# Layer 3 of a graph network: transposes in place of identity products, no column copies, and the dst product in two halves of PE

## The chip, the cores and the metric

The kernel runs on one core of a Trainium2 chip. The metric is the device time of one execution in microseconds (us). Engines are named as in the profile: PE (matmul; PEld is its weight load), DVE, ACT, POOL, SP. A name such as PEq or SPq is the queue of that engine.

## What is computed

Four graph layers work on 12,500 nodes of 96 features and 212,500 edges, which are sorted by their destination node (dst). Each layer gathers node rows by the edges' source (src), makes a message for each edge, sums the messages by dst, and puts a small two-layer network over the nodes; a residual and a layer norm follow. All is f32.

```python
# layer 0: msg = relu(x[src] + edge_attr_32 @ We + be)
# layer 1: msg = gelu(x @ W_pre + b_pre)[src] * edge_attr_96
# layer 2: msg = x[src]
# layer 3:
e = jnp.concatenate([h[src], h[dst]], axis=-1)
e = jax.nn.relu(e @ Wm1 + bm1) @ Wm2 + bm2
e = e * edge_attr_96
m = jax.ops.segment_sum(e, dst, num_segments=n)
z = jnp.concatenate([h, m], axis=-1)
h_new = jax.nn.relu(z @ Wu1 + bu1) @ Wu2 + bu2
# after each layer: x = layernorm(x + layer(x))
```

In layer 3 `concatenate([h[src], h[dst]]) @ Wm1` is computed as a sum: the table stage behind layer 2 multiplies every node once by the upper half of Wm1 (table `tab_a3`) and once by the lower half (`tab_b3`), so that an edge needs `tab_a3[src] + tab_b3[dst]`.

## The kernel before

**Tiling.** The edges are padded to 416 groups of 512. A group is 128 partitions by J = 4 edges. Sixteen groups are a lap; there are 26 laps (25 chunks of nodes and one more). The dst of a group lie within a window of WIN = 64 nodes, found from the sorted list at the start; where that did not hold, a general path (not run here) would be taken.

**Order of the work.** It is written out by hand with semaphores; there is no planner. Each engine runs its own loop over the groups. POOL issues four indirect DMAs a group (`gather`, L519), one for each j, into one of eight slots of `gat`; a slot is free again when the window sum of the group eight before is added (layers 0 to 2) or when PE has read it (layer 3: `pre_ready`). SP loads indices, edge attributes and, in layer 3, for each group the dst row list into `drow` (L423) and 64 rows of `tab_b3` into `bwin` (L426), each row list repeated on 64 partitions. DVE builds a 0/1 matrix `hot` (L983) that tells to which node of the window each edge goes; PE multiplies the messages by it (`window_sums`, L589), and DVE adds the result to the window in the aggregate (L994). The aggregate and x^T live in SBUF, feature by node, in `nodes_a` and `nodes_b`.

**Copied columns.** The last group of each lap gathers only two of its four j. The other 256 rows are taken from x^T in SBUF: ACT copies 256 single columns into `cols` (L836) over thirteen groups, 64 register loads of four node numbers each, from a short list that SP loads (L380). PE turns them into rows (L646) in layers 0 to 2; in layer 3 it multiplies them by Wm1a (L674).

**Layer 3, one group g.** DVE compares `drow` with the window's node numbers: `hotT`, 64 nodes by 512 edges (L1135). In its step PE does, in this order:

- for g-1: the dst product, `bwin` (64 rows) by `hotT`, 512 columns, into one bank (L686, or L671 in the last group of a lap), and onto it, for each j, the gathered rows multiplied by the identity matrix (L688; L678 there). Each f32 product is two instructions in the trace. Then `pre_ready`;
- for g-2: the edge product of `hid` and Wm2 (L596), behind ACT's ReLU, which reads the bank and writes `hid` (L868). The banks alternate between 4 and 5;
- for g-3: the window sums (L589), behind DVE's product with the attributes (L1143);
- in six steps of a lap, the stages of one chunk of nodes: two products with Wu1 (L614, L615), one with Wu2 (L621), and transposes (L626).

**The table stages** behind layers 0 and 2 go over the 25 chunks: two sets of transposes (L749, L760; each f32 transpose is one instruction) and a product (L596 behind layer 0, L779 behind layer 2).

**The start.** ACT issues the load of all of x^T (L786), SP the first indices (L371), the two dst lists (L396, L397) and the weights. DVE finds the windows (L927 to L954) and sends `prep_done`, on which the loops wait; x^T is copied into the aggregate, half by ACT (L856) and half by DVE (L1108).

Of the kernel before, what the change touches and what calls it, by code (L numbers as in the profile page):

```python
# [5 lines left out]
F32 = mybir.dt.float32  # L6
I32 = mybir.dt.int32
ALU = mybir.AluOpType
ACT = mybir.ActivationFunctionType
# [121 lines left out]
def build(nc, a, n_nodes, n_groups):  # L131
# [10 lines left out]
    with ExitStack() as ctx:  # L142
# [22 lines left out]
        bwin = sb("bwin", [WIN, ROWSLOTS, D])  # L165
# [3 lines left out]
        hotT = sb("hotT", [WIN, 2, GE])  # L169
# [8 lines left out]
        part = sb("part", [P, 1])  # L178
        chunk0 = sb("chunk0", [P, NCH])
# [44 lines left out]
        ps = [ctx.enter_context(nc.psum_tensor(f"ps{i}", [P, 512], F32)) for i in range(8)]  # L224
# [112 lines left out]
        def copied(g):  # L337

            return g.slot(LAP) == LAP - 1

        def gat_slot(g):
            return SLOTS if copied(g) else g.slot(SLOTS)
# [5 lines left out]
        def gathered_value(g, l):  # L348

            if copied(g):  # L350
                return lap_value(g, l, 16 * (J - COPIED))
            if g.slot(SLOTS) == SLOTS - 1:
                return lap_value(g, l, 16 * J)
            return slot_value(g, l, 16 * J)
# [8 lines left out]
        def _(sp):  # L363
# [54 lines left out]
            def load_rows(g):  # L418
# [24 lines left out]
            for l in range(4):  # L443
                with sp.If(general == 0):

                    sp_lag = SLOTS + 3
                    for g, c, stage in laps(sp, NCH, LAP, sp_lag):
# [5 lines left out]
                        if g.slot(LAP) == 4 and g.within(G):  # L453
                            load_list(l, g)
# [42 lines left out]
        def _(pool):  # L497
# [26 lines left out]
            def gather_group(l, table, g, early=False):  # L524
                q = gat_slot(g)
                if copied(g) and COPIED == J:
                    return
# [7 lines left out]
                gather(table, q, g.slot(LAP), gathered[q], COPIED if copied(g) else 0)  # L535
# [45 lines left out]
        def _(pe):  # L581
# [71 lines left out]
            for l in range(4):  # L653
                lag = [1, 0, 0, 3][l]
                with pe.If(general == 0):
                    for s, c, stage in laps(pe, NCH, LAP, lag):
# [7 lines left out]
                        if l == 3 and g.within(G) and copied(g):  # L664
                            b, rs = g.slot(2), g.slot(ROWSLOTS)
                            wait_copied(l, g)
                            if COPIED == J:
                                pe.matmul(ps[4 + b][0:D, :], wt("Wm1a"), cols[0:D, :],
                                          start=True, stop=False).then_inc(cols_used, 1)
                            pe.wait_ge(hotT_ready, g.value(1, 1))  # L670
                            mm = pe.matmul(ps[4 + b][0:D, :], bwin[:, rs, :], hotT[:, b, :],  # L671
                                           start=COPIED < J, stop=COPIED == J)
                            if COPIED < J:
                                pe.matmul(ps[4 + b][0:D, 0:COPIED * P], wt("Wm1a"), cols[0:D, :],  # L674
                                          start=False, stop=False).then_inc(cols_used, 1)
                                pe.wait_ge(gathered[SLOTS], gathered_value(g, l))
                                for j in range(COPIED, J):
                                    mm = pe.matmul(ps[4 + b][0:D, j * P:(j + 1) * P],  # L678
                                                   gat[:, SLOTS, j * D:(j + 1) * D], ident[:, :],
                                                   start=False, stop=(j == J - 1))  # L680
                            mm.then_inc(pre_ready, 1)
# [586 lines left out]
```

## Time and profile before

| | before |
|---|---|
| median of 3 runs | 9018.33 us (8847.55 to 9106.2) |
| profiled execution | 8857.71 us, span 8855.8 us, mean granted clock 0.907 |
| PE busy | 5592.6 us, 63% |
| PEld busy | 4442.9 us, 50% |
| DVE busy | 2253.4 us, 25% |
| ACT busy | 4139.9 us, 47% |
| POOL busy | 6293.4 us, 71% |
| the chain that ended last | POOL 52%, PE 23%, issue 19% |

The page of the profile divides the span into 40 slices and gives each engine's busy share in tenths. Matmuls are pipelined, and their ends are modelled: where a row gives four or eight matmuls in one, the time from its start to the start of the next row tells more than its duration. "PEclk" is the granted share of PE's clock; TensorE has two levels, 1.2 GHz (0.5) and 2.4 GHz (1.0). The page prints 9 in PEclk up to slice 32, 5 to 8 behind it. An idle time is written as "idle before <-releaser". The start of a layer can be found by the table that it gathers from: in_x, tab_h, tab_x and tab_a for layers 0 to 3.

### The profile page before, as it was taken

What the parts mean: (1) busy time and instruction counts of PE and PEld (TensorE: products, weight loads), DVE (VectorE), ACT (ScalarE), POOL (GpSimd) and SP (SyncE); (2) the same over time, 40 slices, a digit from 0 to 9 for tenths busy, and PEclk for the clock granted to TensorE, in tenths of its full rate; (3) what the DMA queues carried; (4) which work ended last, traced back from release to release, by engine and by line L of the source; (5) the groups of instructions that cost most, each with busy time, mean ns of one, the idle gap of its engine ahead of it and who ended that gap; (6) DMA issues with size and microseconds to landing.
All of it is one profiled execution on the core that took longest, in us unless ns stands there. A gap on an engine that the chain in (4) does not pass through costs nothing.

```text
span 8855.8 us, 164932 instructions
## 1 busy us (share of the span) xinstructions
PE 5592.6 (63%) x25938; PEld 4442.9 (50%) x25938; DVE 2253.4 (25%) x6702; ACT 4139.9 (47%) x28115; POOL 6293.4 (71%) x6565
## 2 busy tenths in 40 slices
PE   6777777777333333333333333333599999999999
PEld 5666666666233333333223333323477777777666
DVE  2222222224222222222111111111423222223333
ACT  4555555555354444444444444444445343335454
POOL 7777777775777777777677777777567555556776
PEclk9999999999999999999999999999957555558787
DMA  3222222221233333333111111111234332224343
GB/s 84 53 53 54 54 53 54 53 53 57 78 80 81 81 80 81 81 81 81 44 41 40 40 40 40 40 40 40 70 99 112 85 86 81 82 82 110 103 113 95
DMA packets 477338, 614.65 MB, mean 69 GB/s; under 512 B 210328, under 2 KB 332953, under 8 KB 476441
## 3 DMA queue, kind: packets, MB, share of 16 engines
q0 software_dynamic: 206336, 317.34, 15.2%
q1 hardware_dynamic: 270193, 286.46, 10.9%
q10 hardware_dynamic: 112, 4.92, 0.2%
q14 instruction: 670, 5.49, 0.2%
q8 instruction: 27, 0.44, 0.0%
HBM read 583.57 MB, written 24.58 MB: 69 GB/s over the span
## 4 chain that ended last, share of the span: by engine, by line
POOL 52%; PE 23%; issue 19%; DMA 2%; ACT 1%; DVE 1%; POOLq 1%; ACTq 1%; DVEq 0%; SPq 0%
POOL gat L519 52%; PE ps L596 6%; PE ps L688 6%; PE ps L686 5%; PE ps L589 4%; ACT cols L836 1%; DMA gat<-tab_h,idx 1%; ACTq L831 0%; PE ps L749 0%; PE ps L621 0%; PE ps L614 0%; POOLq L533 0%; DMA drow<-in_dst_cols 0%; PE ps L615 0%; DVE st L1002 0%
## 5 line engine op out<-in xcount | busy, mean ns | idle before, releaser
L589 PE MATMUL ps<-hot,msg 128*96 128x64 f32 x9984 | 1744.1, 350 | 1277.7 <-DVE msg L1128 993.3
L589 PEld LDWEIGHTS ps<-hot,msg 128*96 128x96 f32 x9984 | 1594.0, 259 | 1484.5 <-issue 1123.4
L519 POOL DMA_INDIRECT gat<-tab_a,idx x1612 | 1549.2, 961 | 860.6 <-issue 436.9
L836 ACT ACTIVATE cols<-nodes_b 96x1 f32 x13312 | 1650.9, 194 | 776.3 <-issue 718.2
L836 ACT ACTIVATE cols<-nodes_a 96x1 f32 x13312 | 1665.6, 194 | 710.7 <-issue 698.7
L519 POOL DMA_INDIRECT gat<-tab_h,idx x1612 | 1600.5, 993 | 501.4 <-issue 482.4
L519 POOL DMA_INDIRECT gat<-in_x,idx x1612 | 1552.5, 963 | 508.7 <-issue 490.3
L519 POOL DMA_INDIRECT gat<-tab_x,idx x1612 | 1526.3, 947 | 514.3 <-issue 490.3
L589 PE MATMUL ps<-hot,gat 128*96 128x64 f32 x3328 | 634.7, 372 | 1158.6 <-DMA gat<-tab_x,idx 1156.2
L589 PEld LDWEIGHTS ps<-hot,gat 128*96 128x96 f32 x3328 | 568.8, 275 | 1252.7 <-issue 1126.8
L596 PE MATMUL ps<-w,attr 33*128 33x96 f32 x3328 | 840.0, 431 | 52.8 <-issue 52.8
L596 PEld LDWEIGHTS ps<-w,attr 33*128 33x128 f32 x3328 | 740.1, 325 | 135.0 <-issue 89.2
L688 PEld LDWEIGHTS ps<-ident,gat 128*96 128x96 f32 x3120 | 520.3, 227 | 472.6 <-issue 472.6
L983 DVE TENSOR_TENSOR hot<-iota,rel 128x256 f32<-128x256 f32 x1664 | 703.9, 423 | 27.0 <-issue 16.2
L596 PE MATMUL ps<-w,hid 97*128 97x96 f32 x3528 | 672.8, 356 | 44.1 <-ACT hid L868 43.9
L596 PEld LDWEIGHTS ps<-w,hid 97*128 97x128 f32 x3528 | 649.2, 274 | 51.9 <-ACT hid L868 51.4
L994 DVE TENSOR_TENSOR nodes_a<-nodes_a,ps 96x64 f32 x832 | 181.5, 218 | 1879.6 <-PE ps L589 1867.6
L868 ACT ACTIVATE hid<-ps,w 96x512 f32<-96x512 f32 x416 | 282.0, 678 | 785.8 <-PE ps L688 625.6
L686 PE MATMUL ps<-hotT,bwin 64*96 64x512 f32 x780 | 625.9, 895 | 26.2 <-DVE hotT L1135 13.4
L688 PE MATMUL ps<-ident,gat 128*96 128x128 f32 x3120 | 633.5, 368 | 0.0
L1143 DVE TENSOR_TENSOR msg<-ps,attr 128x384 f32<-128x384 f32 x416 | 231.8, 557 | 1398.5 <-PE ps L596 1386.6
L1128 DVE TENSOR_TENSOR msg<-gat,attr 128x384 f32<-128x384 f32 x416 | 236.8, 569 | 1328.8 <-DMA gat<-tab_h,idx 1328.8
(115 smaller groups left out, 3011.7 us busy)
## 6 DMA issues: line engine op xcount, KB each, us to landing
attr<-in_attr SPq DMA_DIRECT2D x832, 192.0 KB
drow<-in_dst_rows SPq DMA_DIRECT2D x416, 128.0 KB
attr<-in_attr0T SPq DMA_DIRECT2D x416, 64.0 KB
gat<-in_x,idx POOLq DMA_INDIRECT x1612
gat<-tab_h,idx POOLq DMA_INDIRECT x1612
gat<-tab_x,idx POOLq DMA_INDIRECT x1612
gat<-tab_a,idx POOLq DMA_INDIRECT x1612
bwin<-tab_b SPq DMA_DIRECT2D x416, 24.0 KB
```

The source lines that it names most:

```text
L519: pool.indirect_dma_start(out=gat[:, to, j * D:(j + 1) * D], out_offset=None, in_=table, in_offset=bass.IndirectOffsetOnAxis(ap=idx[:, ind ...
L589: mm = pe.matmul(ps[b][0:D, 0:WIN], lhs[:, j * D:(j + 1) * D], hot[:, g.slot(4), j * WIN:(j + 1) * WIN], start=(j == 0), stop=(j == J - 1))
L596: mm = pe.matmul(ps[bank][:, j * D:(j + 1) * D], lhs[:, j * P:(j + 1) * P], weights, start=True, stop=True)
L686: pe.matmul(ps[4 + b][0:D, :], bwin[:, rs, :], hotT[:, b, :], start=True, stop=False)
L688: mm = pe.matmul(ps[4 + b][0:D, j * P:(j + 1) * P], gat[:, g.slot(SLOTS), j * D:(j + 1) * D], ident[:, :], start=False, stop=(j == J - 1))
L836: ins = act.activation(cols[0:D, column(place):column(place) + 1], XT[l][:, bass.ds(node, 1)], ACT.Identity)
L868: act.activation(hid[0:D, b, :], ps[4 + b][0:D, :], ACT.Relu, bias=wt("bm1")).then_inc(hid_ready, 1)
L983: dve.tensor_tensor(hot[:, g.slot(4), :].rearrange("p (j w) -> p j w", j=J), iota[:, 0:WIN].unsqueeze(1).to_broadcast([P, J, WIN]), rel[:, ...
L994: dve.tensor_tensor(window, window, ps[g.slot(2)][0:D, 0:WIN], ALU.add).then_inc(window_added, 1)
L1128: dve.tensor_tensor(msg[:, b, :], gat[:, to, :], attr[:, q, 0:J * D], ALU.mult).then_inc(msg_ready, 1)
L1143: dve.tensor_tensor(msg[:, b, :], ps[2 + b][:, 0:J * D], attr[:, q, 0:J * D], ALU.mult).then_inc(msg_ready, 1)
```

## The change

Layer 3 no longer copies columns: all 416 groups gather four times, the last of a lap into the ordinary slot, and ACT, DVE and SP drop the copies and the list there. The gathered rows are put onto the dst product by transposes (`is_transpose=True`) in place of products with the identity. The dst product is split by edges: edges of j 0 and 1 by partitions 0 to 63 into bank 4, edges of j 2 and 3 by partitions 64 to 127 into bank 5. So `bwin` holds the 64 rows twice, `drow` and `hotT` hold one half of the edges on each half of the partitions, SP issues two DMAs for each, and `first_bc` is lowered by 64 on the upper partitions. One group now fills both banks, so PE waits for the ReLU of the group before (`hid_ready`) ahead of each dst product, and the ReLU reads two banks. Outside layer 3, ACT issues the load of x^T only when both dst lists have landed, and the copy of x^T into the aggregate is split into fifths, two for ACT and three for DVE.

```diff
-        bwin = sb("bwin", [WIN, ROWSLOTS, D])
+        bwin = sb("bwin", [2 * WIN, ROWSLOTS, D])
-        hotT = sb("hotT", [WIN, 2, GE])
+        hotT = sb("hotT", [2 * WIN, 2, GE // 2])
...
+        pre = ctx.enter_context(nc.psum_tensor("pre", [P, 2, 512], F32))
+        ps += [pre[:, 0, :], pre[:, 1, :]]
...
-        def copied(g):
-            return g.slot(LAP) == LAP - 1
+        def copied(g, l):
+            return l < 3 and g.slot(LAP) == LAP - 1
...
                 sp.wait_ge(pre_ready, g.value(1, SLOTS - ROWSLOTS + 1))
-                sp.dma_start(drow[0:WIN, rs, :], a["dst_rows"][bass.ds(g.value(), 1), :].to_broadcast([WIN, GE])
-                             ).then_inc(row_loaded[rs], 16)
+                for h in range(2):
+                    sp.dma_start(drow[h * WIN:(h + 1) * WIN, rs, 0:GE // 2],
+                                 a["dst_rows"][bass.ds(g.value(), 1), h * (GE // 2):(h + 1) * (GE // 2)]
+                                 .to_broadcast([WIN, GE // 2])).then_inc(row_loaded[rs], 16)
                 first = sp.value_load(first_i[0:1, bass.ds(g.value(), 1)], min_val=0, max_val=N)
-                sp.dma_start(bwin[:, rs, :], tab_b3[bass.ds(first, WIN), :]).then_inc(row_loaded[rs], 16)
+                for h in range(2):
+                    sp.dma_start(bwin[h * WIN:(h + 1) * WIN, rs, :], tab_b3[bass.ds(first, WIN), :]
+                                 ).then_inc(row_loaded[rs], 16)
...
-                        if g.slot(LAP) == 4 and g.within(G):
+                        if l < 3 and g.slot(LAP) == 4 and g.within(G):
                             load_list(l, g)
...
                         g = s.back(1)
-                        if l == 3 and g.within(G) and copied(g):
...
-                        elif l == 3 and g.within(G):
-                            b, rs = g.slot(2), g.slot(ROWSLOTS)
+                        if l == 3 and g.within(G):
+                            b, rs = g.slot(2), g.slot(ROWSLOTS)
+                            if g.back(1).within(G):
+                                pe.wait_ge(hid_ready, g.value())
                             pe.wait_ge(gathered[g.slot(SLOTS)], gathered_value(g, l))
                             pe.wait_ge(hotT_ready, g.value(1, 1))
-                            pe.matmul(ps[4 + b][0:D, :], bwin[:, rs, :], hotT[:, b, :], start=True, stop=False)
+                            for h in range(2):
+                                half = slice(h * WIN, (h + 1) * WIN)
+                                pe.matmul(pre[0:D, h, 0:GE // 2], bwin[half, rs, :], hotT[half, b, :],
+                                          start=True, stop=False)
                             for j in range(J):
-                                mm = pe.matmul(ps[4 + b][0:D, j * P:(j + 1) * P],
+                                mm = pe.matmul(pre[0:D, j // 2, j % 2 * P:(j % 2 + 1) * P],
                                                gat[:, g.slot(SLOTS), j * D:(j + 1) * D], ident[:, :],
-                                               start=False, stop=(j == J - 1))
+                                               start=False, stop=(j % 2 == 1), is_transpose=True)
                             mm.then_inc(pre_ready, 1)
...
+            act.wait_ge(dst_loaded, 32)
             act.dma_start(nodes_a[:, 0:NP], a["xT"]).then_inc(x_loaded, 16)
...
-                        at = slice(piece * (NP // 4), (piece + 1) * (NP // 4))
+                        at = slice(piece * (NP // 5), (piece + 1) * (NP // 5))
...
-                            act.activation(hid[0:D, b, :], ps[4 + b][0:D, :], ACT.Relu,
-                                           bias=wt("bm1")).then_inc(hid_ready, 1)
+                            act.activation(hid[0:D, b, :].rearrange("d (h e) -> d h e", h=2), pre[0:D, :, 0:GE // 2],
+                                           ACT.Relu, bias=wt("bm1")).then_inc(hid_ready, 1)
...
-                        if g.within(G):
+                        if l < 3 and g.within(G):
                             copy_columns(l, g)
...
-            link(dve.tensor_scalar(first_bc[:, :], first_bc[:, :], part[:, 0:1], None, ALU.add))
+            link(dve.tensor_scalar(fold[:, :], part[:, :], WIN - 0.5, -float(WIN), ALU.is_gt, ALU.mult))
+            link(dve.tensor_scalar(first_bc[:, :], first_bc[:, :], part[:, 0:1], fold[:, 0:1], ALU.add, ALU.add))
...
-                                dve.tensor_scalar(hotT[:, b, :], drow[0:WIN, rs, :],
-                                                  first_bc[0:WIN, bass.ds(s.value(), 1)], None,
+                                dve.tensor_scalar(hotT[:, b, :], drow[:, rs, 0:GE // 2],
+                                                  first_bc[:, bass.ds(s.value(), 1)], None,
                                                   ALU.is_equal).then_inc(hotT_ready, 1)
```

## Rows read from the trace of the kernel before

**Rows 1.** The page, part 2: busy tenths of PE and POOL in 40 slices.

```profile
PE   6777777777333333333333333333599999999999
...
POOL 7777777775777777777677777777567555556776
```

**Rows 2.** Line 519, gathers of layers 1 and 2: ns min/median/max, first and last start us.

```profile
L519 POOL DMA_INDIRECT gat<-tab_h,idx x1612: 940/944/1420, 2176.6 to 4266.8; - x180
L519 POOL DMA_INDIRECT gat<-tab_x,idx x1612: 940/944/2633, 4291.5 to 6307.8; - x180
```

**Rows 3.** Table of stretches: PE, PEld, DVE, ACT, POOL busy; PEclk, DMA, GB/s.

```profile
6423.00:8830.00 2407.00, 2332.41 (x10953) 1704.38 (x10953) 734.14 (x2095) 1100.45 (x7142) 1543.39 (x1606) 0.66 0.35 96
```

**Rows 4.** Waits in 6423 to 8830: engine and line, releaser: us, times, longest.

```profile
POOL gat L519 <- PE ps L688: 405.4, 181, 6.5
```

**Rows 5.** Timeline, one lap of layer 3: start us, us, instruction, [idle before <-releaser].

```profile
7797.93 1.44 PE L589 MATMUL ps<-hot,msg 128*96 128x64 f32 x8
...
7799.29 2.02 PE L686 MATMUL ps<-hotT,bwin 64*96 64x512 f32 x2
...
7800.57 0.48 SPq L423 DMA_DIRECT2D drow<-in_dst_rows  x1
...
7801.24 2.02 PE L688 MATMUL ps<-ident,gat 128*96 128x128 f32 x8
...
7803.06 1.86 PE L596 MATMUL ps<-w,hid 97*128 97x96 f32 x8
7803.30 0.68 ACT L868 ACTIVATE hid<-ps,w 96x512 f32<-96x512 f32 x1 [2.94 <-PE ps L688]
...
7804.71 1.43 PE L589 MATMUL ps<-hot,msg 128*96 128x64 f32 x8
...
7810.52 2.02 PE L686 MATMUL ps<-hotT,bwin 64*96 64x512 f32 x2
...
7819.06 2.02 PE L686 MATMUL ps<-hotT,bwin 64*96 64x512 f32 x2
...
7832.48 0.85 PE L626 MATMUL ps<-ident,buf_a 96*128 96x96 f32 x4
```

**Rows 6.** Timeline of PE, two dst products of another lap of layer 3.

```profile
6620.37 1.09 PE L686 MATMUL ps<-hotT,bwin 64*96 64x512 f32 x2
...
6623.96 1.09 PE L686 MATMUL ps<-hotT,bwin 64*96 64x512 f32 x2
```

**Rows 7.** Timeline of PE, table stage behind layer 0.

```profile
2092.31 1.06 PE L760 MATMUL ps<-ident,nrm 128*96 128x128 f32 x4
2093.16 1.86 PE L596 MATMUL ps<-w,hid 97*128 97x96 f32 x8
```

**Rows 8.** Timeline of PE: table stage behind layer 2, then one lap of layer 3.

```profile
6334.72 2.77 PE L779 MATMUL ps<-w,hid 96*128 96x192 f32 x8
...
6338.78 1.47 PE L779 MATMUL ps<-w,hid 96*128 96x192 f32 x8
...
7382.94 2.02 PE L688 MATMUL ps<-ident,gat 128*96 128x128 f32 x8
7384.76 1.86 PE L596 MATMUL ps<-w,hid 97*128 97x96 f32 x8
...
7387.28 1.10 PE L671 MATMUL ps<-hotT,bwin 64*96 64x512 f32 x2
```

**Rows 9.** DMA issues: engine, xcount, KB each, us to landing.

```profile
nodes_a<-in_xT ACTq DMA_DIRECT2D x1, 4800.0 KB, 26.7
```

**Rows 10.** Timeline of the start, POOL, DVE and ACT.

```profile
19.37 1.11 POOL L519 DMA_INDIRECT gat<-in_x,idx  x1 [16.51 <-DMA idx<-in_src_cols]
...
34.12 2.29 DVE L927 TENSOR_REDUCE hi<-attr 104x4 f32<-104x2048 int32 x1 [34.00 <-DMA drow<-in_dst_cols]
...
53.95 5.61 ACT L856 ACTIVATE nodes_b<-nodes_a 96x3200 f32<-96x3200 f32 x2
...
63.05 0.22 DVE L994 TENSOR_TENSOR nodes_b<-nodes_b,ps 96x64 f32 x1 [1.59 <-PE ps L589]
```

More of the change, by code:

```diff
@@ L178, in build @@
         part = sb("part", [P, 1])
+        fold = sb("fold", [P, 1])
         chunk0 = sb("chunk0", [P, NCH])
@@ L223, in build @@
         ROWS = [6, 2, 6]
-        ps = [ctx.enter_context(nc.psum_tensor(f"ps{i}", [P, 512], F32)) for i in range(8)]
+        ps = [ctx.enter_context(nc.psum_tensor(f"ps{i}", [P, 512], F32)) for i in range(4)]
+        pre = ctx.enter_context(nc.psum_tensor("pre", [P, 2, 512], F32))
+        ps += [pre[:, 0, :], pre[:, 1, :]]
+        ps += [ctx.enter_context(nc.psum_tensor(f"ps{i}", [P, 512], F32)) for i in range(6, 8)]
         weights_loaded = sem("weights_loaded")
@@ L335, in slot_value, with gat_slot @@
             return g.uses(SLOTS).value(per, per * (layers * (G // SLOTS) + 1))
-        def copied(g):
-            return g.slot(LAP) == LAP - 1
-        def gat_slot(g):
-            return SLOTS if copied(g) else g.slot(SLOTS)
+        def copied(g, l):
+            return l < 3 and g.slot(LAP) == LAP - 1
+        def gat_slot(g, l):
+            return SLOTS if copied(g, l) else g.slot(SLOTS)
         def lap_value(g, l, per=1, plus=1):
@@ L524, in gather_group @@
             def gather_group(l, table, g, early=False):
-                q = gat_slot(g)
-                if copied(g) and COPIED == J:
+                q = gat_slot(g, l)
+                if copied(g, l) and COPIED == J:
                     return
@@ L534, in gather_group @@
                 pool.nop(nofuse=True)
-                gather(table, q, g.slot(LAP), gathered[q], COPIED if copied(g) else 0)
+                gather(table, q, g.slot(LAP), gathered[q], COPIED if copied(g, l) else 0)
             for g in range(SLOTS):
@@ L1105, in _ @@
                 if l < 3:
-                    for piece in range(2, 4):
-                        at = slice(piece * (NP // 4), (piece + 1) * (NP // 4))
+                    for piece in range(2, 5):
+                        at = slice(piece * (NP // 5), (piece + 1) * (NP // 5))
                         ins = dve.tensor_scalar(AGG[l][:, at], XT[l][:, at], 1.0 if l < 2 else bnv[:, 7:8], None,
@@ L1116, in _ @@
                             build_hot(l, s)
-                            to = gat_slot(s)
-                            if l < 2 and (not copied(s) or COPIED < J):
+                            to = gat_slot(s, l)
+                            if l < 2 and (not copied(s, l) or COPIED < J):
                                 dve.wait_ge(gathered[to], gathered_value(s, l))
-                            if l < 2 and copied(s):
+                            if l < 2 and copied(s, l):
                                 dve.wait_ge(rows_made, lap_value(s, l))
@@ L1149, in _ @@
                             node_chunk(l, c, stage)
-                        if ACT_QUADS < QUADS and s.within(G):
+                        if ACT_QUADS < QUADS and l < 3 and s.within(G):
                             copy_columns(l, s)
```

30 lines of the change are left out of this document (7 added, 23 removed).

## The prediction

> **What bounds the kernel now.** I read the page's slices first, then a table of stretches, then the waits, then the matmuls in order of time. In the slices [rows 1] POOL stands at 7 tenths almost throughout. That is its ceiling: a gather is 0.944 us and the next starts 1.25 after it, as layer 2's 1612 gathers show [rows 2], so a POOL that never waits is busy for 75%. In the last ten slices POOL falls to 5 while PE rises to 9. Those slices are layer 3. Its loop runs from 6423 us to 8830: 2407 us for 416 groups, or 5.79 us for each; PE is busy for 97% of it at a mean granted clock of 0.66 [rows 3]. POOL there waits 405 us for L688, the last product ahead of a slot's release [rows 4]. So layers 0 to 2 are paced by POOL's gathers, layer 3 by PE, and PE's pace there is set by its clock. At the low level (1.2 GHz) a group takes 6.78 us start to start, with nothing between: 1.95 dst product (L686), 1.82 eight identity products (L688), 1.65 edge product (L596), 1.36 window sums (L589) [rows 5]. At the high level (2.4 GHz) it takes 3.59 us [rows 6]. POOL needs four gathers a group; in layer 1, which loads the same edge attributes, 1612 gathers took 2090 us, 1.297 each [rows 2], so 5.19 us a group. PE at the low level is slower than that, at the high level faster: it catches up, starts to wait, and the clock falls again.
>
> **The sum's base.** The sum is made against the profiled execution, 8857.7 us (span 8855.8). The median of the runs shown is 9018, the range 8848 to 9106. I read this spread as the clock's: every group at the low level would add 3.19 us over the high one, while layers 0 to 2 hang on POOL. A result at the profile's own time would thus be 1.8% under the median. About 2%, 8838 to 9198 here, is what a measurement of this kernel can tell from no change.
>
> **PE, layer 3, low level.** The four transposes. Each identity product is two instructions now, a transpose is one: the table stage issues the same shape (128 rows, 96 columns of weights, 128 moving) as L760, four instructions, 0.85 us start to start against 1.82 for the eight of L688 [rows 5, 7]. The L596 behind it is 1.86 us long, as in layer 3 at 0.50, so this stretch was at the low level, whatever the clock's line of the page prints there. Eight L688 behind L686 take 0.12 more than eight times 0.2125, a cost of the change of shape; some of it will come again, so I take 0.90. Bounds: 0.85 and 1.82 (if adding onto the dst product splits it in two again). Gain 0.92.
>
> The dst product. Now two instructions of 512 columns, 1.95 together [rows 5]; then two products of 256 columns, four instructions of a quarter of it, 0.49 each. No row shows two products in the two halves of PE, so it is bounded from both sides. If nothing overlaps it stays 1.95, or 2.15 if each instruction keeps what L686 has over its columns (0.975 an instruction against 0.85 for four times the 128 columns of an L760 at 0.2125). If both instructions of one half lie beside both of the other it is 0.98. I take 1.5: the code issues the first half's two instructions and then the second half's two, and if instructions start in order, the second instruction of the first half can have the first of the second half beside it, and nothing else: three steps of 0.49. It is nearer to L686 than to the other end because both instructions of a half still share their rows. Gain 0.45. The Trainium skill (TensorE: Matmul & The Clock Gate, Part 3, the mechanism) says that matmuls in different row groups run at once, about 4 ns apart, and never change their order of start or end. By that rule it is these three steps; no row here shows it.
>
> A group at the low level is then 1.5 + 0.90 + 1.65 + 1.36 = 5.41 us. The node chunk of a lap adds 4.45 (7799.29 to 7810.52, less 6.78), 1.76 (7810.52 to 7819.06, less 6.78) and about 0.7 (L626) [rows 5]: 6.9 us, in 24 laps.
>
> The clock. At 7386 it rises right behind eight L688 and eight L596, both over nearly all rows of PE: the dst product behind them is 1.10 long, the one at 7799 is 2.02 [rows 5, 8]. This is one of the loop's twenty rises, and each has that pair ahead of it. The change takes the four extra full-row instructions away. PE with L596 and L589 alone, as in layer 0, stays low. I therefore take the low level throughout: 416 x 5.41 + 24 x 6.9 = 2416 us, against 2407 now. That is the heart of the forecast: a group's work falls by 1.37 us, and the high-clock stretches that this loop has now go with it. All low, the present loop would be 416 x 6.78 + 166 = 2986. The Trainium skill (TensorE: Matmul & The Clock Gate, Part 4) says that transposes do not count as busy for the clock; by it the level stays low for certain. The trace speaks half against it: the first rise, at 6339, comes in the table stage, where transposes lie among L779's products (eight in 2.77, then in 1.47) [rows 8]. Where they count, the rise can come back only if the dst product is short too; that is a rival.
>
> **The rest of layer 3.** ACT loses 256 column copies a lap; where they now delay its ReLU (L868) PE waits, but the paces above are those without such waits, so nothing more is to be had. The single pre buffer makes PE wait for the ReLU of group g-1 ahead of group g's dst product. What queues behind that wait is all of PE's group, and behind that POOL's slot. The ReLU is 0.68 us [rows 5] and starts when pre is done; PE has L596 and L589 between, 3.0 us, so it is hidden, zero. In the step where ACT waits for the variance and loads the root's table it may be late by up to 0.7, 24 times: 0 to 17 us, 5 taken. POOL gets 52 more gathers, 52 x 1.30 = 67 us, hidden while PE needs 5.8 a group with its chunk and POOL 5.2; uncovered, POOL's floor is 1664 x 1.297 = 2158. It works 5.19 a group and PE 5.8, so the cover is thin. SP issues five DMAs a group for three, 0.48 each [rows 5]: 1.3 to 2.3 us, hidden in 5.4 (POOL's queue has none of them), and the list load and its wait for ACT go. More and smaller packets land in slots loaded four groups ahead: zero. DVE's comparison goes from 64 x 512 to 128 x 256, hidden.
>
> **The start.** ACT issues the 4800 KB of x^T at once [rows 9], and the 16 KB of indices beside them release POOL's first gather only at 19.37; DVE's lists arrive at 34.1 [rows 10]. With x^T behind both lists, the indices should land by about 4. In layer 0 POOL waits for nothing afterwards, so what it starts earlier it ends earlier. The check is the first window: lists (1.7 MB and 0.7 MB of weights, at the 0.23 MB/us of the first 34 us, an estimate) by 12, x^T 26.7 us later [rows 9] at 39, the fill (5.6 now) 4.5, the first window added 3.5 behind it as now [rows 10], at 47; POOL's eight slots last 32 x 1.25 + 3 from 4, to 47. So the stall is about 2: gain 13, bounds 0 and 16. The fills (two fifths and three fifths for halves) are otherwise behind POOL's first gathers: zero.
>
> Sum: 8857.7 - 2407 + 2416 + 5 - 13 = 8859; I say 8855.
>
> **Rivals.** A, the forecast (0.45): three steps, low clock. With 1.35 to 1.7 for the dst product, 8790 to 8940.
> B (0.20): both halves overlap fully, or transposes keep the clock up part of the time, so that PE at 4.9 or less is under POOL's pace and POOL becomes the bound: 8857.7 - 2407 + 2158 - 13 and some 10 at the ends, 8606; at POOL's pace of layer 2, 1.25, 8530; with the clock up only some of the time, up to 8780. For it: the rise at 6339 among transposes. Against: the order of the four instructions.
> C (0.28), slower: the halves run one after the other. At the dst product, L686's place, each group costs 1.95 to 2.15, and the clock still stays low: 416 x (5.86 to 6.06) + 166 = 2604 to 2687, total 9047 to 9130. It decides from about 1.9 us on, where it passes the median. For it: all four use the same 96 columns of PE and one instruction queue; against: they write two banks.
> D (0.07): the transposes are split in two as the products were, or the ReLU's wait comes out each group: 0.7 to 0.9 x 416, 9150 to 9230. For it: they add onto a product, which L760 doesn't. Against: same shape, same form.
>
> **Numbers.** 8855 for A. The range reaches from 8680, which takes in about half of B, over all of A to C's high end, 9130: that leaves out the rest of B and D, 0.17. A alone is 8790 to 8940. Faster by over 2% (under 8838): B and about 0.4 of A, 0.38. Slower by over 2% (over 9198): part of D and a bad tail of C, 0.06. Within: 0.56.
>
> **What would show it.** Start to start of the first dst instruction and the first transpose at the low level: 1.5 (A), 1.0 (B), 1.95 or more (C). Transposes: 1664 instructions at L688's place, 0.85 to 0.9 for four; 3328 would be D. The granted clock of the loop: 0.50 (A, C); if 0.66 or more, my reading of the clock was wrong, and the time falls towards B. POOL's wait for PE small in B, still hundreds of us in C. POOL's first gather at about 4 us and layer 0's last one 13 us earlier. PE waiting for L868 ahead of the dst product: tens of us at most.

## The result, and the profile after

| | before | after |
|---|---|---|
| median | 8932.94 us (8831.98 to 9106.2, 4 runs) | 8532.28 us (8528.1 to 8540.74, 4 runs) |
| ratio after / before | | 0.9692, 95% interval 0.9633 to 0.975 |
| profiled execution | 8857.71 us | 8533.22 us, span 8531.3 us |

The change makes the kernel 3.1% faster. (The ratio leaves the slower runs of the kernel before out, so it lies above that of the two medians, 0.955.) The time is far below the forecast of 8855 and below the low end of the range, 8680. It is, within 3 us, the price that the prediction wrote for rival B "at POOL's pace of layer 2, 1.25", 8530.

The page of the kernel after, part 2, busy tenths in 40 slices and the granted clock of PE; then part 4, the chain that ended last, by engine:

```profile
PE   6777777777433333333333333333358999899888
...
ACT  4555555555444444444444444444441111111111
POOL 7777777776677777777777777777757777777776
PEclk9999999999999999999999999999995656666666
...
POOL 67%; issue 23%; PE 4%; DMA 2%; DVE 1%; POOLq 1%; ACT 1%; DVEq 0%; ACTq 0%; SPq 0%
```

In the last ten slices POOL stands at 7 where it stood at 5 to 7 [rows 1], and PE's share of the chain that ended last went from 23% to 4%. The copies of ACT are gone from these slices (ACT stood at 3 to 5 tenths and stands at 1). The kernel is now paced by POOL's gathers in all four layers.

The table of stretches of the kernel after, columns as in [rows 3], for layer 3's loop:

```profile
6423.00:8500.00 2077.00, 1888.34 (x10098) 1498.56 (x10096) 669.87 (x2081) 316.47 (x481) 1572.82 (x1646) 0.63 0.46 116
```

The granted clock is no higher than before, 0.63 against 0.66, yet PE is busy for 91% instead of 97%. POOL's share went from 64% to 76%, its ceiling. The gathers of layer 3 in the kernel after (ns min/median/max, first and last start in us), and their group on the page (busy, mean ns, idle before them):

```profile
L529 POOL DMA_INDIRECT gat<-tab_a,idx x1664: 940/944/1643, 6399.5 to 8496.2; - x185
...
L529 POOL DMA_INDIRECT gat<-tab_a,idx x1664 | 1590.8, 956 | 516.9 <-issue 514.1
```

1664 gathers in 2096.7 us are 1.260 each. Nearly all of the idle time ahead of them is "issue", that is, what a gather costs POOL beyond its 0.944. The wait for PE, 405.4 us before [rows 4], is 2.7. From the first gather of layer 3 to the end of the span it was 2440.2 us (6415.6 to 8855.8) and is now 2131.8 (6399.5 to 8531.3): 308 of the 324.5 us that the span lost. The other 16 lie ahead of it, in layer 1, whose gathers took 2090.2 us [rows 2] and now take 2073.6. Its code is not changed, and in the kernels below the same stage takes 2059 to 2069. Of the kernel before there is one trace only, so whether the change has a part in these 16 us stays open.

The timeline of the kernel after, one group at the low level, line and tiles by the numbers of the changed kernel (L682 dst products, L685 transposes, L606 edge product, L599 window sums):

```profile
6838.48 1.17 PE L682 MATMUL pre<-hotT,bwin 64*96 64x256 f32 x4
6839.59 1.09 PE L685 MATMUL pre<-ident,gat 128*96 128x128 f32 x4
6840.47 1.86 PE L606 MATMUL ps<-w,hid 97*128 97x96 f32 x8
6842.12 1.44 PE L599 MATMUL ps<-hot,msg 128*96 128x64 f32 x8
```

Start to start: 1.11 dst products, 0.88 transposes, 1.65, 1.36 up to the next group's L682 at 6843.48. That is 5.00 us where it was 6.78 [rows 5]. POOL needs four gathers, 5.04 us. With the chunk's 6.9 us over sixteen groups PE needs 5.43 at the low level, a little more than POOL, so the clock has to rise only some of the time for PE to keep up. It does, as the windows further down show.

### The profile page after: what moved, and what is told of

It is laid out like the page before. It is cut to its first block, busy times and chain, and to the rows that moved or that the text cites. A ratio compares the mean times of both kernels' runs of the same rounds, so it can differ in the third digit from the quotient of the medians.

```text
span 8531.3 us, 150573 instructions
## 1 busy us (share of the span) xinstructions
PE 5164.0 (61%) x25158; PEld 4250.5 (50%) x25158; DVE 2197.4 (26%) x6706; ACT 3356.4 (39%) x21459; POOL 6320.0 (74%) x6617
## 4 chain that ended last, share of the span: by engine, by line
POOL 67%; issue 23%; PE 4%; DMA 2%; DVE 1%; POOLq 1%; ACT 1%; DVEq 0%; ACTq 0%; SPq 0%
POOL gat L529 67%; DMA gat<-tab_h,idx 1%; PE ps L606 1%; PE ps L599 1%; PE pre L682 1%; PE pre L685 0%; PE pre L606 0%; PE ps L746 0%; ACT cols L835 0%; POOLq L543 0%; DVE nrm L1022 0%; POOLq L544 0%; DVEq L989 0%; PE ps L757 0%; DVE st L1002 0%
## 5 line engine op out<-in xcount | busy, mean ns | idle before, releaser
L599 PE MATMUL ps<-hot,msg 128*96 128x64 f32 x9984 | 1770.6, 354 | 1263.9 <-DVE msg L1128 976.5
L599 PEld LDWEIGHTS ps<-hot,msg 128*96 128x96 f32 x9984 | 1624.2, 263 | 1468.1 <-issue 1108.6
L529 POOL DMA_INDIRECT gat<-tab_a,idx x1664 | 1590.8, 956 | 516.9 <-issue 514.1
L599 PE MATMUL ps<-hot,gat 128*96 128x64 f32 x3328 | 634.7, 372 | 1159.6 <-DMA gat<-tab_x,idx 1148.9
L599 PEld LDWEIGHTS ps<-hot,gat 128*96 128x96 f32 x3328 | 568.7, 275 | 1253.7 <-issue 1127.5
L835 ACT ACTIVATE cols<-nodes_b 96x1 f32 x6656 | 826.5, 194 | 481.7 <-issue 454.2
L867 ACT ACTIVATE hid<-pre,w 96x512 f32<-96x512 f32 x416 | 283.7, 682 | 1504.3 <-PE pre L685 1442.1
L606 PE MATMUL ps<-w,attr 33*128 33x96 f32 x3328 | 840.0, 431 | 50.8 <-issue 50.8
L606 PEld LDWEIGHTS ps<-w,attr 33*128 33x128 f32 x3328 | 740.1, 325 | 133.0 <-issue 87.2
L606 PE MATMUL ps<-w,hid 97*128 97x96 f32 x3328 | 670.1, 371 | 0.0
L606 PEld LDWEIGHTS ps<-w,hid 97*128 97x128 f32 x3328 | 655.5, 291 | 3.4
L682 PE MATMUL pre<-hotT,bwin 64*96 64x256 f32 x1664 | 421.2, 597 | 188.9 <-DMA gat<-tab_a,idx 157.8
L1124 DVE TENSOR_TENSOR raw<-ps,gat 128x384 f32<-128x384 f32 x416 | 231.8, 557 | 1006.8 <-DMA gat<-in_x,idx 826.6
L864 ACT ACTIVATE msg<-raw 128x384 f32<-128x384 f32 x416 | 215.7, 519 | 504.6 <-DVE raw L1124 446.8
```

What stands on the lines that cost most here:

```text
L529: pool.indirect_dma_start(out=gat[:, to, j * D:(j + 1) * D], out_offset=None, in_=table, in_offset=bass.IndirectOffsetOnAxis(ap=idx[:, ind ...
L599: mm = pe.matmul(ps[b][0:D, 0:WIN], lhs[:, j * D:(j + 1) * D], hot[:, g.slot(4), j * WIN:(j + 1) * WIN], start=(j == 0), stop=(j == J - 1))
L606: mm = pe.matmul(ps[bank][:, j * D:(j + 1) * D], lhs[:, j * P:(j + 1) * P], weights, start=True, stop=True)
L682: pe.matmul(pre[0:D, h, 0:GE // 2], bwin[half, rs, :], hotT[half, b, :], start=True, stop=False)
L835: ins = act.activation(cols[0:D, column(place):column(place) + 1], XT[l][:, bass.ds(node, 1)], ACT.Identity)
L864: act.activation(msg[:, b, :], raw[:, b, :], ACT.Relu).then_inc(msg_ready, 1)
```

## The experiments

All kernels are edits of the changed kernel, and their line numbers move with the edits. The first four share one chip and the kernel before with a median of 8875.12 us.

**One product over one set of rows, transposes kept (a1_transposes).** This is the change without its halves: what remains is the transposes and the missing copies.

```diff
-        bwin = sb("bwin", [2 * WIN, ROWSLOTS, D])
-        hotT = sb("hotT", [2 * WIN, 2, GE // 2])
+        bwin = sb("bwin", [WIN, ROWSLOTS, D])
+        hotT = sb("hotT", [WIN, 2, GE])
...
-                            if g.back(1).within(G):
-                                pe.wait_ge(hid_ready, g.value())
...
-                            for h in range(2):
-                                half = slice(h * WIN, (h + 1) * WIN)
-                                pe.matmul(pre[0:D, h, 0:GE // 2], bwin[half, rs, :], hotT[half, b, :],
-                                          start=True, stop=False)
+                            pe.matmul(pre[0:D, b, :], bwin[:, rs, :], hotT[:, b, :], start=True, stop=False)
```

> The changed kernel, but with the dst product of layer 3 as one product of 64 rows by 512 columns into one bank, banks in turn and no wait for the ReLU of the group before; transposes and no copies stay. Theory 1 (the dst product's two halves carry the gain: they took 1.10 us at the low clock, where 1.95 would stay): a group at the low level is 1.95 + 0.89 + 3.01 = 5.85 us, over POOL's 5.0, and without the full-row products the clock hardly rises: loop 416 x 5.85 + 166 = about 2600 us, total 8530 + (2600 - 2098) = about 9030, slower than before. Theory 2 (the transposes carry the gain, and they keep the clock up as the identity products did): group work at the high level is 3.1 us, the clock rises often, POOL stays the bound, total 8530 to 8650.

Measured: 9019.01 us (9016.28 to 9020.9, 4 runs), ratio to before 1.0291 (1.0244 to 1.0339). The table of stretches of this kernel:

```profile
6440.00:8440.00 2000.00, 1987.58 (x7246) 1363.01 (x7246) 576.14 (x1626) 247.65 (x376) 1245.12 (x1306) 0.50 0.34 91
```

PE is busy for 99% and the clock is 0.50 over the whole stretch: it never rose. Without the halves the kernel is no faster than before, and rather slower: by 2.9% against the runs that the ratio counts, by 1.6% against the median, 8875.12, and within the range of the twelve runs of the kernel before on this chip (8668.5 to 9160.32). PE's group is shorter than before at the same clock (5.85 us against 6.78), but before had a mean of 0.66 and this one has none of it. This is the loss that the prediction feared, and the next kernel shows it on the same chip without that doubt.

**The same with identity products (a2_no_copies).** Only the copies are missing then; the edit is a1's and `is_transpose=True` dropped.

> The changed kernel with the one dst product of a1 and with identity products in place of the transposes, so that of layer 3's changes only the missing copies are left. Theory 1: PE's work of a group is that of before (6.78 us at the low level, 3.59 at the high one), only the last group of a lap is plainer, and the clock rises as before: loop 2180 to 2450, total 8620 to 8880, within a few per cent of before. Rival (ACT's copies held PE back through the ReLU): 100 us or more faster than before at the same granted clock.

Measured: 8693.6 us (8632.79 to 8737.24, 9 runs), ratio 0.9935 (0.9867 to 1.0002). The clock of the loop is back, at 0.70, and so is the spread from run to run. In this form of the kernel transposes in place of products cost 325 us (9019 against 8694), though they take 0.9 us off each group at equal clock. That dropping the copies alone brings something is not settled: the interval ends at 1.

**The halves with identity products (a3_halves).** The changed kernel and `is_transpose=True` dropped, nothing else.

> The changed kernel with identity products in place of the transposes; the two halves of the dst product, the two banks and the missing copies stay. Theory 1 (PE only has to stay under POOL's pace on the mean, and full-row products lift the clock): a group is 1.10 + 1.82 + 3.01 = 5.93 us at the low level, over POOL's 5.0, but the clock is up more than half of the time; POOL stays the bound, total 8520 to 8560, as the changed kernel, with a higher granted clock. Rival (what counts is the group's time at the low level): 416 x 5.93 + 166 = 2633, total about 9060.

Measured: 8518.72 us (8513.78 to 8522.24, 4 runs), ratio 0.9719 (0.9674 to 0.9764). The stretch of this kernel, and in a second fence the same stretch of the kernel after:

```profile
6440.00:8440.00 2000.00, 1645.96 (x11383) 1372.64 (x11381) 652.55 (x2030) 307.02 (x467) 1515.14 (x1592) 0.85 0.48 117
```

```profile
6440.00:8440.00 2000.00, 1819.02 (x9738) 1443.48 (x9738) 649.22 (x2024) 305.56 (x465) 1516.63 (x1587) 0.63 0.46 116
```

POOL did the same number of gathers within five in both (1592 against 1587 records), and PE has time to spare in both. With more matmul work PE is busy for less time, because the clock is 0.85. The halves carry the gain: beside a2, which lacks only them, it is 175 us (8519 against 8694). The last kernel of this section (c4_halves_copies) has of the change only the halves with their wait for the ReLU and the start (a later x^T, copied in fifths), and takes 8452 us, less than any run of the kernel before. The transposes, the first thing in the change's name, bring nothing in time (8519 on this chip without them, 8532 with them on another).

**Both products on one half (a4_same_rows).** Two products of 256 columns into two banks, with the wait for the ReLU and the transposes, but both on partitions 0 to 63.

```diff
-                                half = slice(h * WIN, (h + 1) * WIN)
-                                pe.matmul(pre[0:D, h, 0:GE // 2], bwin[half, rs, :], hotT[half, b, :],
+                                half = slice(h * (GE // 2), (h + 1) * (GE // 2))
+                                pe.matmul(pre[0:D, h, 0:GE // 2], bwin[:, rs, :], hotT[:, b, half],
```

> The changed kernel with both dst products on partitions 0 to 63, so that they can't lie in two halves of PE; two products of 256 columns, two banks, the wait for the ReLU and the transposes stay. Theory 1 (the gain of the dst product is that both halves run at once): the four instructions take 1.95 to 2.15 us at the low level instead of 1.10, loop 2600 to 2700, total 9030 to 9130. Rival (two shorter products into two banks are cheaper in themselves, or the halves overlapped only by one step, 1.5): 1.1 to 1.5 us and a total under 8860.

Measured: 9015.83 us (9010.12 to 9022.17, 4 runs), ratio 1.0285 (1.0237 to 1.0332), clock 0.50 over the same stretch. Its timeline:

```profile
7008.15 2.02 PE L678 MATMUL pre<-hotT,bwin 64*96 64x256 f32 x4
7010.10 1.09 PE L681 MATMUL pre<-ident,gat 128*96 128x128 f32 x4
```

The dst products take 1.95 us from start to start where the halves take 1.11. Neither two banks nor two products of 256 columns do it: the rows of PE do. The distance from here to the changed kernel is 484 us by the medians. 0.84 us a group is 416 x 0.84 = 349 of it at the low level; the rest I put down to the clock's rises, which this kernel does not have.

**The order of the four instructions (b1_half_by_half, b2_halves_in_turn).** The dst product as four products of 128 columns, eight instructions: first both of the lower half and then both of the upper; or the halves in turn.

```diff
-                            for h in range(2):
-                                half = slice(h * WIN, (h + 1) * WIN)
-                                pe.matmul(pre[0:D, h, 0:GE // 2], bwin[half, rs, :], hotT[half, b, :],
-                                          start=True, stop=False)
+                            for h, k in [(0, 0), (0, 1), (1, 0), (1, 1)]:
+                                half, part_cols = slice(h * WIN, (h + 1) * WIN), slice(k * P, (k + 1) * P)
+                                pe.matmul(pre[0:D, h, part_cols], bwin[half, rs, :], hotT[half, b, part_cols],
+                                          start=(k == 0), stop=False)
```

The other has `[(0, 0), (1, 0), (0, 1), (1, 1)]`.

> The changed kernel with the dst product as four products of 128 columns, in this order: both of partitions 0 to 63, then both of partitions 64 to 127 (eight instructions of about 0.24 us at the low clock). Theory 1 (each half of PE takes its own matmuls as they come, so that the order written does not matter): 1.1 to 1.3 us from the first to the first transpose, total 8520 to 8600. Theory 2, the prediction's step (matmuls start in the order written; the changed kernel escaped it only because the instructions of its two products were interleaved): only the end of the first half's lies beside the start of the second's, seven steps or 1.7 us, total about 8950.

> As b1, but the four products in turn: half 0, half 1, half 0, half 1. Both theories: each product has its neighbour in the other half, 1.1 to 1.3 us, total 8520 to 8600. Only if four short products cost something in themselves is it above the changed kernel's 1.10; so it is the measure for b1.

Measured, one run each: 8538.9 and 8543.65 us. From the first dst instruction to the first transpose it is 1.11 us for the first, 1.10 for the second, so the written order does not count. The timeline of the kernel with half after half, and in a second fence of the one with the halves in turn:

```profile
7009.04 1.18 PE L682 MATMUL pre<-hotT,bwin 64*96 64x128 f32 x8
7010.15 1.09 PE L685 MATMUL pre<-ident,gat 128*96 128x128 f32 x4
```

```profile
7009.22 1.17 PE L682 MATMUL pre<-hotT,bwin 64*96 64x128 f32 x8
7010.32 1.09 PE L685 MATMUL pre<-ident,gat 128*96 128x128 f32 x4
```

The kernel with half after half again, cut to what starts between 7009.0 and 7009.2 us:

```profile
7009.04 0.54 PE L682 MATMUL pre<-hotT,bwin 64*96 64x128 f32 x2
```

Two of the eight instructions start within 14 ns of each other. On one half, in a4_same_rows, no two start together: its four are 0.43 to 0.54 us apart. So these two are of different halves. In the changed kernel the same cut, 7403.8 to 7404.2, shows two 256-column instructions that start 7 ns apart:

```profile
7403.88 0.75 PE L682 MATMUL pre<-hotT,bwin 64*96 64x256 f32 x2
```

Three steps, as the prediction had them, would give the second start 0.49 us later, outside this cut. The transpose behind them starts at 7404.98, 1.10 later, two steps. The steps of a half are paced by that half alone.

**No transposes (b3_no_transposes).** Do the transposes count for the clock? This kernel leaves them out, and with them the gathered rows' share of the sum.

```diff
-                            for j in range(J):
-                                mm = pe.matmul(pre[0:D, j // 2, j % 2 * P:(j % 2 + 1) * P],
-                                               gat[:, g.slot(SLOTS), j * D:(j + 1) * D], ident[:, :],
-                                               start=False, stop=(j % 2 == 1), is_transpose=True)
```

> The changed kernel without the transposes of layer 3: the gathered rows are waited for but not added, all else stays. POOL is the bound, total 8510 to 8530 under each theory; what tells them apart is the clock of the loop. Theory 1 (transposes count as PE's work for the clock): without them it stays at 0.50 in the loop. Theory 2 (they don't count): it rises as often as in the changed kernel, mean 0.63.

Measured, one run: 8549.99 us. The stretch of this kernel:

```profile
6440.00:8440.00 2000.00, 1838.65 (x8091) 1401.52 (x8087) 640.94 (x1992) 302.01 (x461) 1519.35 (x1577) 0.50 0.47 116
```

With transposes the clock of this stretch is 0.63, without them 0.50, and there was no rise. It is also the kernel in which PE waits for POOL at the low level, for 8% of the time, so two readings are left: that the transposes count themselves, or that their 0.88 us a group only keeps PE from pausing. The time, 18 us above the kernel after and 6 to 11 above the two kernels before this one, which share its chip, does not need the clock: POOL waits for PE nowhere in its layer 3. It is above the 8510 to 8530 that was expected, and one run doesn't tell why.

**The start (c1_start_before, c2_start_bounds).** One lets ACT issue x^T at once, as before; the other lets it wait for the window bounds instead of the lists.

```diff
-            act.wait_ge(dst_loaded, 32)
+            act.wait_ge(bounds_loaded, 32)
```

> The changed kernel with x^T issued first again, as before the change. Theory 1 (the later x^T only moved the wait: DVE's two small stores of the windows' bounds now come back 24 us late, behind x^T): POOL's first gather at 19 us instead of 3.5, first window added at about 62 us instead of 60, layer 0's last gather within 3 us of the changed kernel's 2064. Rival, the prediction's step: layer 0 ends 13 us later.

> The changed kernel with x^T issued only when the windows' bounds are back in SBUF. If the start's chain is lists, bounds, x^T, fill, first window: bounds back at about 20 us, x^T landed at 46 to 48, first window added at 54 to 57 instead of 60, so layer 0 ends 3 to 6 us sooner. Rival (x^T is not on the path): no difference.

Measured, one run each: 8529.63 and 8528.64 us, the kernel after being 8528.1 to 8540.74. The whole edit of the start is worth nothing that can be measured. The timeline of the kernel after shows why:

```profile
3.46 1.11 POOL L529 DMA_INDIRECT gat<-in_x,idx  x1 [0.61 <-issue]
...
10.49 0.41 ACTq L785 DMA_DIRECT2D nodes_a<-in_xT  x1
10.50 2.29 DVE L926 TENSOR_REDUCE hi<-attr 104x4 f32<-104x2048 int32 x1 [10.37 <-DMA drow<-in_dst_cols]
...
15.71 0.37 SPq L411 DMA_DIRECT2D bounds_dram<-span  x1
...
39.12 0.35 SPq L414 DMA_DIRECT2D first_bc<-bounds_dram  x1
...
51.96 4.55 ACT L855 ACTIVATE nodes_b<-nodes_a 96x2560 f32<-96x2560 f32 x2
...
59.99 0.22 DVE L994 TENSOR_TENSOR nodes_b<-nodes_b,ps 96x64 f32 x1 [1.66 <-PE ps L599]
```

The gathers start at 3.46 instead of 19.37 [rows 10], and the lists are in DVE's hands at 10.5 instead of 34.1, as forecast. But the bounds of the windows are then stored to memory and read back spread over the partitions (L411, L414). The store is issued at 15.71, with x^T on its way since 10.49, and the read behind it only at 39.12: 23.4 us for a few hundred numbers. The first window is added at 59.99, 3 us earlier than before, and POOL, with its eight slots full, waits for it for 17.7 us: what was gained ahead of the wait is lost in it. The timeline of the kernel with x^T behind the bounds:

```profile
15.87 0.37 SPq L411 DMA_DIRECT2D bounds_dram<-span  x1
...
18.53 0.35 SPq L414 DMA_DIRECT2D first_bc<-bounds_dram  x1
...
22.02 0.41 ACTq L785 DMA_DIRECT2D nodes_a<-in_xT  x1
```

The read is issued 2.7 us after the store, but x^T is then issued only at 22.02 and lands at about 49.5, and the first window comes at 57.56. The last gather of layer 0 starts at 2063 before, 2064 after, 2072 with x^T first, 2067 with x^T last. Both expectations missed here (within 3 us of 2064, and 3 to 6 us sooner); the other kernels with the start of the kernel after have it at 2067 to 2071, so these differences are of the size that one start shows from kernel to kernel.

**The copies back (c3_copies_back, c4_halves_copies).** If POOL is the bound of layer 3, the gathers that the copies saved are worth something again. The first keeps the changed kernel and takes the copied columns back in layer 3: in the last group of a lap, two of four gathers give way to a product of `cols` and Wm1a, and only j 2 and 3 are transposed. The second has identity products in place of the transposes besides, and x^T behind the bounds.

```diff
-            return l < 3 and g.slot(LAP) == LAP - 1
+            return g.slot(LAP) == LAP - 1
...
-                            for j in range(J):
+                            if copied(g, l):
+                                pe.matmul(pre[0:D, 0, 0:COPIED * P], wt("Wm1a"), cols[0:D, :],
+                                          start=False, stop=True).then_inc(cols_used, 1)
+                            for j in range(COPIED if copied(g, l) else 0, J):
...
-                        if l < 3 and g.within(G):
+                        if g.within(G):
                             copy_columns(l, g)
```

> The changed kernel with the copied columns back in layer 3: the last group of a lap gathers two j and takes the other two from x^T by a product with Wm1a, ACT copies 256 columns a lap. 52 gathers less. Theory 1 (POOL is the bound of the loop everywhere): 52 x 1.25 = 65 us less, total about 8467. Rival (PE is nearly the bound as well: a lap at the low clock is 16 x 5.0 + 6.9 = 87 us against POOL's 80, and ACT's copies delay the ReLU on which PE now waits): 0 to 30 us less, 8500 to 8532.

> The version that the experiments point to: a3 (halves of PE for the dst product, identity products in place of transposes) with the copied columns back in layer 3 and x^T behind the bounds. a3 had the clock up for most of the loop, so PE has room: 52 gathers less should show in full, 65 us, and the start gives 3 to 6: about 8450. Rival (ACT's copies delay the ReLU, PE falls behind): 8480 to 8520.

Measured, 4 runs each: 8450.79 us (8447.42 to 8453.23) and 8451.79 (8448.67 to 8454.88). Both beat the changed kernel by 81 us (8532.28), and by 77 the one with x^T behind the bounds, which ran on their chip (8528.64). They are the best of this study. The gathers of layer 3 in the kernel with the copies back:

```profile
L529 POOL DMA_INDIRECT gat<-tab_a,idx x1612: 940/944/1563, 6389.8 to 8417.3; - x180
```

52 fewer gathers, and 2027.5 us instead of 2096.7: 69 us, or 52 x 1.26 = 66 and a little. Of the other 12, ten lie ahead of layer 3's first gather, where runs differ, and two behind its last. ACT is busy for 54% of the loop with the copies in it. PE waits 119.9 us for its ReLU, but it has that time to spare: POOL waits 8.5 us for PE in all. The two kernels end within 1 us of each other at clocks of 0.69 and 0.86, once more because PE has time to spare.

## Why the prediction was wrong, point by point

The method of the sum held: the times of PE's group, plus its chunk, against POOL's pace. Four of its readings failed, and they add up. Forecast 8859, profiled 8533, a miss of 326 us.

**"I take 1.5: ... if instructions start in order".** Measured 1.11 (changed kernel), 1.11 (half after half), 1.10 (in turn), 1.95 (both on one half). The full overlap was given as the lower bound, 0.98, and it is that with the 0.12 that a change of shape costs. The term was too large by 0.4 us: a group is 5.00 us and not 5.41, and all low the loop would be 416 x 5.00 + 166 = 2246 us instead of 2416. That is 170 us of the miss. The forecast rested on the Trainium skill (TensorE: Matmul & The Clock Gate, Part 3): matmuls in different row groups start about 4 ns apart and never change their order of start. The first half is seen here (7 ns). As to the second, the half-by-half kernel shows the first instruction of the upper half starting 14 ns beside the first of the lower, though the whole lower half is written ahead of it. In this case the measurement decides: each half takes up its own work.

**"I therefore take the low level throughout."** The granted clock is 0.63, not 0.50. The failing step is the reading that each rise needs the eight L688 and eight L596 ahead of it [rows 8]. A rise of the kernel after, where there are no identity products (dst products from 1.17 to 0.68 long):

```profile
6896.21 1.17 PE L682 MATMUL pre<-hotT,bwin 64*96 64x256 f32 x4
6897.31 1.09 PE L685 MATMUL pre<-ident,gat 128*96 128x128 f32 x4
6898.19 1.85 PE L606 MATMUL ps<-w,hid 97*128 97x96 f32 x8
6899.85 0.85 PE L599 MATMUL ps<-hot,msg 128*96 128x64 f32 x8
6900.63 0.68 PE L682 MATMUL pre<-hotT,bwin 64*96 64x256 f32 x4
```

The table of stretches of the same kernel, ahead of that moment and behind it:

```profile
6880.00:6900.00 20.00, 20.00 (x92) 15.86 (x93) 4.96 (x13) 3.41 (x5) 15.12 (x17) 0.50 0.35 90
6901.00:6920.00 19.00, 14.85 (x132) 12.22 (x129) 10.76 (x41) 3.67 (x7) 14.42 (x16) 1.00 0.55 140
```

PE is busy without a gap at 0.50, then the clock is 1.00, PE catches up and pauses for a fifth of the time. With POOL as the bound, the loop takes 2097 us instead of 2246: 149 us of the miss. The worry itself was right, and its place was wrong: with the transposes and the dst product on one half the clock does stay at 0.50 for all of layer 3 (9019 and 9016 us). What the trace of before could not tell is which of the instructions lift the clock, and it should have been priced as open instead of decided. The prediction had the rule of the Trainium skill (TensorE: Matmul & The Clock Gate, Part 4) that transposes do not count as busy for the clock. The trace agrees in so far as they lift it less than the products do (0.63 against 0.85 with halves, 0.50 against 0.70 without). It does not show them to count for nothing: taking them out brought 0.63 down to 0.50. Since PE then also pauses, that is not proof of the contrary either.

**POOL's floor.** The prediction took 1.297 us a gather from layer 1 and had 1.25 from layer 2 beside it. Layer 3 ran at 1.260. Had B come in at 1.297, 2158 us, the result would have been about 8594; the lower pace explains the rest. That the result is within 3 us of B's 8530 is partly luck: that price has 2080 us for the loop and 13 us gained at the start, and measured were 2097 and nothing at the start, with 16 us in layer 1 that were not forecast. The 67 us for 52 more gathers were priced right and hidden by the forecast under PE; in fact they are uncovered, and the kernel with the copies back gets 69 of them.

**The start, 13 us.** Nothing came of it. The indices and lists were early as computed; what the estimate left out is the store and read of the window bounds between `dst_loaded` and `prep_done`, which shared the DMA engines with x^T. It took the first window at 47 from the landing of x^T at 39; x^T was copied at 51.96, once `prep_done` was there, and the window added at 59.99.

With these terms the miss is 170 + 149 - 13, and 16 us ahead of layer 3: 322 of 326.

**What was right.** A transpose onto the dst product stays one instruction: there are 1664, four of them in 0.88 us (0.90 taken), so D is out. The wait for the ReLU costs 1 to 4 us in all (5 taken). SP's two more DMAs a group, the copy in fifths and the larger comparison of DVE show up nowhere. The edge product, the window sums and the chunk cost what they cost before at equal clock. Rival C's slower case was built as a kernel, both products on one half: 1.95 us as it said, and 9016 us against its 9047 at the low end.

**The chances.** B had 0.20, with its main term, full overlap, told as a bound and its price of 8530 written out. Against it stood one argument, the order of the instructions, which came from a rule and no row. A rule that no row of the case bears out was a weak ground for giving A more than twice as much, and the range of the likeliest case should not have ended at 1.35 for a term whose bound was 0.98.

## What to carry to other kernels

When an engine's clock depends on its load, price a change of that engine at both levels, and ask which level it leaves the loop in: here 0.9 us less work a group made the kernel slower without the halves (9019 us against 8694) and was worth nothing with them. Independent products of 64 rows belonged in both halves of PE, in whatever order they were written. When the bound moves to another engine, count again what earlier edits had taken off that engine: whether the copied columns were worth dropping under the PE bound is not settled (0.9935, 0.9867 to 1.0002), but under the POOL bound having dropped them cost 52 gathers, 69 us.

## What the runs showed of the hardware

- Two f32 products of 64 rows, 256 columns each, in the two halves of PE take 1.10 us together at 1.2 GHz, and 1.95 on one half. Their first instructions start 7 ns apart. Written half after half, the first instruction of the upper half does not wait for the rest of the lower half (14 ns).
- Over 2000 us with PE busy for 99%, the clock stayed at 0.50 in two kernels (transposes, dst product on one half), while lighter loads with both halves in use had it at 0.62 to 0.86 (0.50 without the transposes). A full PE is not by itself a fast one.
- A small store to memory took 23.4 us, until the read behind it could be issued, beside a transfer of 4800 KB of another queue, and 2.7 us when that transfer was held back.
- The kernels whose layer 3 hangs on POOL repeat within 13 us, those with the clock at 0.50 throughout within 12, and those in which PE is the bound and the clock changes do not: 104 us in nine runs without the copies, and 8601 to 9160 over all runs of the kernel before. The mean granted clock of twenty of these runs is on record, and it orders them: in seventeen the time rises at every step as the clock falls, from 8624 us at 0.934 to 9160 at 0.870; in the other three, whose printed mean lies over 0.2 lower, it does so too (8601 at 0.696, 8925 at 0.666, 9114 at 0.650). So the spread goes with the clock. What makes the clock differ from run to run no run shows.
